# Feed-forward network in the attention steps instead of in the first stage

## The edit

The feed-forward network leaves project. Project now stores the turned normalised rows (xn_rows) in place of the gate, has two sets of buffers and PSUM banks for its projections, computes k and v in one matmul, and converts the integer weights on GpSimd at its end. In attend, each batch has 32 pieces of the network, 24 of one 128 x 512 hidden tile of gate or up, and 8 of the final 128 x 256 sums; each follows a slot's scores on TensorE and takes one use of the scores' ring of three banks. ScalarE reads a gate tile twice (tanh, and a copy of the half), an up tile once, and a sum twice; GpSimd multiplies and splits, silu(x) being x/2 + x/2 tanh(x/2). The output projection of the batch before moves to other slots. The normalised outputs are written in place on o_b, and the gate stays in gate_b without a trip through device memory.

```diff
@@ project: TensorE, one chunk @@
-                        for m in range(KH):
-                            if m == TURN and ahead:
-                                turn_xn(c + 1)
-                            gate_up(c, m, sub, large)
-                        if ahead:
-                            project_chunk(c + 1, 1 - sub)
-                        down(c, ahead, large)
+            def step(i, sub, ahead):
+                n = 2 * i + sub
+                pe.wait_ge(xn_t_done, KD * (n + 1))
+                pe.wait_ge(v_done, n - 1 + v0)
+                project_rows(0, sub)
+                if ahead(1):
+                    turn_xn(n + 1)
+                pe.wait_ge(low_done, R * (n - 1) + low0)
+                for r in range(1, R):
+                    project_rows(r, sub)
+                turn_v(n, sub)
...
@@ attend: where the pieces stand @@
+    PROJECT = {slot: (hq, t) for hq, slots in enumerate([(3, 5, 8, 10), (13, 16, 18, 19)]) for t, slot in enumerate(slots)}
+    PIECES = {}
+    for chunk, (rows, sums) in enumerate([((0, 2, 6, 11, 14, 21, 22, 24, 26, 27, 29, 30), (34, 35, 37, 38)),
+                                          ((39, 40, 42, 43, 45, 46, 48, 49, 51, 52, 54, 55), (60, 61, 62, 63))]):
+        PIECES |= {slot: (("gate", "up")[n % 2], chunk, n // 2) for n, slot in enumerate(rows)}
+        PIECES |= {slot: ("down", chunk, n) for n, slot in enumerate(sums)}
...
@@ attend: TensorE @@
+            def feed_forward(b, s, large):
+                kind, chunk, n = PIECES[s]
+                use = score_use(b, s, PER_GROUP)
+                pe.wait_ge(s_read, use + 1 - S_BANKS + read0)
+                bank = score_use(0, s, PER_GROUP) % S_BANKS
...
+                        products = [(part[:, m, tok], ffn_views(w_half, KD, KH)[2][:, m])
+                                    for m in range(KH) for part in (h_high, h_low)]
...
+                        products = [(ffn_views(w_half, KD, KH)[w][:, k, hid], part[:, k])
+                                    for k in range(KD) for part in (rows_high, rows_low)]
+                accumulate(out, products).then_inc(s_filled, 1)
...
+                    if s in PIECES:
+                        feed_forward(b, s, large)
...
@@ attend: ScalarE @@
+                    nc.scalar.activation(gate_tanh[:, n % 2], psum[:, bank], ACT.Tanh, scale=half)
+                    nc.scalar.activation(gate_half[:, n % 2], psum[:, bank], ACT.Copy, scale=half).then_inc(s_read, 1)
+                elif kind == "up":
+                    act.wait_ge(h_done, hidden - 1 + h0)
+                    nc.scalar.activation(up_part[:, n % 2], psum[:, bank], ACT.Copy,
+                                         scale=H_SCALE / XN_SCALE).then_inc(s_read, 1)
+                else:
...
+                    nc.scalar.activation(sum_tanh[:, n % 2], psum[:, bank, 0:dim], ACT.Tanh, scale=half)
+                    nc.scalar.activation(sum_half[:, n % 2], psum[:, bank, 0:dim], ACT.Copy,
+                                         scale=half).then_inc(s_read, 1)
...
@@ attend: GpSimd @@
+            def hidden_values(b, chunk, m):
+                n, buf = KH * (CHUNKS * b + chunk) + m, m % 2
+                pool.wait_ge(s_read, piece_use(b, ("up", chunk, m)) + 1 + read0)
+                nc.gpsimd.tensor_tensor(up_part[:, buf], up_part[:, buf], gate_half[:, buf],
+                                        ALU.mult).then_inc(h_step, 1)
+                pool.wait_ge(h_step, 4 * n + 1)
+                nc.gpsimd.tensor_tensor(gate_tanh[:, buf], gate_tanh[:, buf], up_part[:, buf],
+                                        ALU.mult).then_inc(h_step, 1)
+                pool.wait_ge(h_step, 4 * n + 2)
+                for out in (h_high, h_t):
+                    nc.gpsimd.tensor_tensor(out[:, m], gate_tanh[:, buf], up_part[:, buf], ALU.add).then_inc(h_step, 1)
+                pool.wait_ge(h_step, 4 * n + 4)
+                nc.gpsimd.tensor_tensor(h_low[:, m], h_t[:, m], h_high[:, m], ALU.subtract).then_inc(h_done, 1)
```

More of the change, by code:

```diff
@@ L33 @@
 SCORE_SCALE = HEAD_DIM ** -0.5
+EXACT = 128
+XN_SCALE = 2.0 ** 8
+H_SCALE = 2.0 ** -8
 TERMS = [(0, 0), (1, 0), (0, 1)]
@@ L173, in first_reductions, with project @@
                 self.reduce_max(dve, unit // self.UNITS, unit % self.UNITS, unit, use)
-def project(nc, psum, ident, maxima, x, w_q, w_k, w_v, w_gate_t, w_up_t, w_down_t, q_parts, k_parts, v_out, gate_out):
+def project(nc, psum, ident, maxima, x, w_q, w_k, w_v, w_gate_t, w_up_t, w_down_t, w_full, w_half, w_large,
+            q_parts, k_parts, v_out, xn_out):
     tokens, dim = x.shape
@@ L305, in project, with steps @@
-        QK_STORES = 4 * 16
-        turned0, xn_t0, v0, gate0, gate_up0, h0, h_low0, low0, down0 = 1, 1, 1, 4, 2 * KH, 2, 1, 1, 1
-        stored0 = 16
+        QK_STORES = R * 16
+        low0, v0, v_turned0, stored0 = R + 1, 2, 1, 16
         block = ctx.enter_context(nc.Block())
[L314 to L318, removed]
+        def steps(engine, step):
+            with engine.Fori(0, CHUNKS // 2 - 2) as i:
+                for sub in range(2):
+                    step(i, sub, lambda n: True)
+            for i in range(CHUNKS // 2 - 2, CHUNKS // 2):
+                for sub in range(2):
+                    step(i, sub, lambda n, c=2 * i + sub: c + n < CHUNKS)
@@ L320, in _, with proj_bank, proj_rows @@
+        def proj_bank(r, sub):
+            return 2 + R * sub + r
+        def proj_rows(r):
+            return slice(0, P) if r else K_ROWS
         @block.sync
         def _(sp):
-            sp.sem_inc(qk_stored, stored0)
+            for sub in range(2):
+                sp.sem_inc(qk_stored[sub], stored0)
+                sp.sem_inc(xn_stored[sub], stored0)
             sp.sem_inc(v_stored, stored0)
-            sp.sem_inc(gate_stored, stored0)
             for half in range(maxima.HALVES):
@@ L326, in _, with load_x @@
                 sp.sem_inc(maxima.max_in[half], maxima.MAX_IN0)
[L328 to L335, removed]
+            def load_x(n, sub):
+                sp.wait_ge(xn_done, n - 1)
+                sp.dma_start(x_t[:, sub], x_v[n]).then_inc(x_in[sub], 16)
@@ L336, in store_projections @@
                 sp.wait_ge(v_done, n + 1 + v0)
                 sp.dma_start(v_v[n], v_t[:]).then_inc(v_stored, 16)
[L339 to L355, removed]
+                if not ahead(3) and ahead(2):
+                    for other in range(2):
+                        sp.wait_ge(qk_stored[other], QK_STORES * (i + (other <= sub)) + stored0)
+                    sp.wait_ge(v_stored, 16 * (n + 1) + stored0)
+                    sp.wait_ge(maxima.ones_done, 2)
+                    maxima.load_step(sp, 0, 0)
@@ L431, in scale_projections @@
                 dve.wait_ge(tops_step, 7)
[L432 to L445, removed]
@@ L447, in pair @@
-            def pair(i, last):
-                for sub in range(2):
-                    c, ahead = 2 * i + sub, not (last and sub == 1)
-                    if ahead:
-                        normalise(c + 1, i + sub, 1 - sub)
-                    for m in range(KH):
-                        hidden_values(c, m)
-                    if ahead:
-                        split_projections(c + 1)
-            normalise(0, 0, 0)
-            scale_projections()
-            dve.wait_ge(ffn_weights_in, 3 * 16)
@@ new lines, in scale_projections, with step @@
+                nc.vector.tensor_scalar(wq[:], wq[:], balance[:, 0:1], 1.0 / XN_SCALE, ALU.mult,
+                                        ALU.mult).then_inc(proj_weights_scaled, 1)
+            def step(i, sub, ahead):
+                n = 2 * i + sub
+                split_projection(n, 0, sub)
+                if ahead(2):
+                    normalise(n + 2, sub)
+                if ahead(3):
+                    statistics(n + 3, i + 1 + sub, 1 - sub)
+                if not ahead(2) and ahead(1):
+                    dve.wait_ge(ffn_weights_in, 3 * 16)
+                    nc.vector.tensor_reduce(w_largest[:], w_int[:].rearrange("p w n -> p (w n)"), AX.X, ALU.max,
+                                            apply_absolute_value=True).then_inc(largest_done, 1)
+                for r in range(1, R):
+                    split_projection(n, r, sub)
@@ L467, in _ @@
+            statistics(0, 0, 0)
+            normalise(0, 0)
+            scale_projections()
+            statistics(1, 0, 1)
+            normalise(1, 1)
+            statistics(2, 1, 0)
+            steps(dve, step)
             dve.wait_ge(largest_turned, 1)
-            nc.vector.tensor_reduce(w_largest_all[:], psum[0:1, 7, 0:P], AX.X, ALU.max).then_inc(largest_done, 1)
+            nc.vector.tensor_reduce(w_largest_all[:], psum[0:1, 0, 0:P], AX.X, ALU.max).then_inc(largest_done, 1)
             dve.wait_ge(largest_done, 2)
@@ L498, in pair @@
-            def pair(i, last):
-                for sub in range(2):
-                    c, ahead = 2 * i + sub, not (last and sub == 1)
-                    if ahead:
```

(229 more changed lines are left out.)

353 lines of the change are left out of this document (145 added, 208 removed).

## The program it belongs to

```python
def reference(x, Wq, Wk, Wv, Wo, w_gate, w_up, w_down):   # x: 16 x 1024 x 256, float32
    xn = layernorm(x)
    # attention: 16 heads of 16, 4 groups of keys and values, no mask
    q, k, v = xn @ Wq, xn @ Wk, xn @ Wv
    weights = softmax(q k^T * 16 ** -0.5)
    s = (weights @ v) @ Wo
    # feed-forward network: hidden 768, integer weights (-127 to 127) times 1/127
    h = silu(xn @ wg.T) * (xn @ wu.T)
    g = silu(h @ wd.T)
    return x + s * g
```

## The kernel as it stood

| | before |
|---|---|
| time, median of 3 runs (lowest to highest) | 3501.47 us (3491.15 to 3502.1) |
| profiled execution: its own time / its span | 3487.81 us / 3485.9 us |
| mean granted clock of TensorE, share of full | 0.988 |
| PE busy, share of the span | 3330.9 us, 96% |
| DVE busy | 2938.9 us, 84% |
| ACT busy | 2473.0 us, 71% |
| POOL busy | 499.5 us, 14% |
| first stage, 100 to 400 us: PE / DVE / ACT / POOL busy of 300 us | 300.00 / 167.47 / 120.93 / 144.01 us |
| the same: DMA share, GB/s | 0.28, 84 |
| attention, 1800 to 2400 us: PE / DVE / ACT / POOL busy of 600 us | 583.47 / 568.19 / 491.52 / 33.02 us |
| the same: DMA share, GB/s | 0.24, 72 |

### One profiled run, no edit

One profiled execution on the slowest core, in us unless ns is written; L12 is line 12 of the kernel. 1 busy time (PEld: TensorE's weight loads), 2 busy tenths in 40 slices (PEclk: granted clock), 3 DMA queues, 4 the chain that ended last, 5 costly groups with the idle time before them and its releaser, 6 DMA issues.

```text
span 3485.9 us, 71873 instructions
## 1 busy us (share of the span) xinstructions
PE 3330.9 (96%) x21187; PEld 1095.0 (31%) x21187; DVE 2938.9 (84%) x3381; ACT 2473.0 (71%) x4770; POOL 499.5 (14%) x425
## 2 busy tenths in 40 slices
PE   7999999979999999999999999999999999999996
PEld 3555555532222222222222222222222222222222
DVE  5555555569999999999999999999899999999992
ACT  2444444428888878787878787878787878888785
POOL 3444444420000000001010101010101000000001
PEclk9999999979999999999999999999999999999998
DMA  3222222232222222222222222231312122222211
GB/s 102 81 81 80 84 83 84 83 79 60 59 82 61 79 64 74 63 74 63 79 62 85 63 74 77 65 97 44 93 48 90 54 86 59 86 59 82 61 55 48
DMA packets 323470, 253.22 MB, mean 73 GB/s; under 512 B 126848, under 2 KB 283776, under 8 KB 323200
## 3 DMA queue, kind: packets, MB, share of 16 engines
q1 hardware_dynamic: 323200, 249.56, 24.3%
HBM read 155.06 MB, written 93.32 MB: 71 GB/s over the span
## 4 chain that ended last, share of the span: by engine, by line
PE 60%; issue 6%; DVE 5%; ACT 3%; DMA 1%; SPq 1%; ACTq 1%; POOL 0%; DVEq 0%; POOLq 0%
PE psum L907 25%; PE psum L895 20%; PE psum L123 10%; DVE minus_max L152 5%; PE psum L917 3%; ACT o_sum L978 2%; PE psum L130 1%; ACT probs L987 1%; DMA q_stack<-max_parts 0%; SPq L101 0%; ACTq L986 0%; DMA outputs<-o_sum 0%; SPq L112 0%; DMA inv_wide<-inverses 0%; SPq L103 0%
## 5 line engine op out<-in xcount | busy, mean ns | idle before, releaser
L987 ACT ACTIVATE probs<-psum 128x512 f32<-128x512 f32 x4096 | 2138.1, 606 | 521.7 <-PE psum L895 521.5
L152 DVE TENSOR_REDUCE minus_max<-psum 128x1 f32<-128x1024 f32 x2048 | 2395.9, 1217 | 109.5 <-PE psum L123 84.5
L895 PE MATMUL psum<-q_stack,k_stack 50*128 50x512 f16 x4096 | 1192.8, 383 | 64.6 <-ACT probs L987 25.8
L907 PE MATMUL psum<-probs,v_ones 128*32 128x512 f32 x8192 | 1094.1, 606 | 12.8 <-ACT o_sum L978 2.7
L123 PE MATMUL psum<-k_stack,q_stack 48*128 48x512 f16 x4096 | 984.2, 387 | 30.0 <-DVE minus_max L152 17.4
L895 PEld LDWEIGHTS psum<-q_stack,k_stack 50*128 50x128 f16 x4096 | 294.6, 94 | 1152.7 <-ACT probs L987 966.7
L1065 POOL TENSOR_TENSOR o_norm_t<-o_b,inv_wide 128x1024 f32<-128x1024 f32 x32 | 75.4, 2357 | 2170.4 <-DMA inv_wide<-inverses 2170.4
L123 PEld LDWEIGHTS psum<-k_stack,q_stack 48*128 48x128 f16 x4096 | 219.4, 93 | 406.0 <-DVE minus_max L152 305.9
L442 DVE SCALAR_TENSOR_TENSOR h_t<-psum,silu_gate 128x512 f32<-128x512 f32 x192 | 132.8, 692 | 224.4 <-ACT silu_gate L673 224.4
L564 PE MATMUL psum<-xn_high,w_half 128*128 128x512 f16 x768 | 292.5, 381 | 8.6 <-issue 8.6
L564 PE MATMUL psum<-xn_low,w_half 128*128 128x512 f16 x768 | 292.1, 380 | 0.0
(11 more groups left out here) (70 smaller groups left out, 1307.9 us busy)
## 6 DMA issues: line engine op xcount, KB each, us to landing
q_stack<-q_parts SPq DMA_DIRECT2D x768, 64.0 KB, 2.4
outputs<-o_sum SPq DMA_DIRECT2D x128, 256.0 KB, 2.2
x_t<-x SPq DMA_DIRECT2D x32, 512.0 KB, 4.4
q_parts<-parts SPq DMA_DIRECT2D x64, 256.0 KB, 2.1
gate_rows<-gate_t SPq DMA_DIRECT2D x32, 512.0 KB, 3.1
x_b<-x SPq DMA_DIRECT2D x16, 1024.0 KB, 8.7
gate_b<-gate_rows SPq DMA_DIRECT2D x16, 1024.0 KB, 10.8
o_b<-outputs SPq DMA_DIRECT2D x64, 256.0 KB
```

The source lines that it names most:

```text
L152: self.nc.vector.tensor_reduce(self.minus_max[:, half, unit:unit + 1], self.psum[:, bank:bank + 2].rearrange("p a n -> p (a n)"), AX.X, AL ...
L895: pe.matmul(psum[:, n % S_BANKS], maxima.k_stack[rows, g, kt * P:(kt + 1) * P], maxima.q_stack[rows, g, half, HEAD_AT[j]], start=True, sto ...
L907: ins = pe.matmul(psum[32 * j:32 * j + 32, O_BANK], maxima.v_ones[:, g, kt], probs[:, kt % NR, HEAD_AT[j]], start=(kt == 0), stop=(kt == K ...
L987: nc.scalar.activation(probs[:, kt % NR, j], psum[:, (PER_GROUP * s + j) % S_BANKS], ACT.Exp, scale=SCORE_SCALE).then_inc(exp_done, 1)
```

## Expected

TensorE was to bound the first stage; in attention VectorE carried the batch, with three engines near full. First stage 340 us, 16 batches of 186 us and a tail of 25 gave 3341, near 3340 us, between 3210 and 3450 us.

## Measured

The edit cost 11.3% of the run time.

The changed kernel took 3891.87 us (median of 4 runs, 3886.15 to 3893.08) against 3496.63 us for the kernel before (median of 4 runs): a ratio of 1.1127, 95% interval 1.1101 to 1.1153. The profiled execution has a span of 3884.1 us.

The account below looks back on a forecast made before the run.

Parts of the forecast that it names:

- a second term: In attention, the time each of 32 pieces per batch adds after slack: 0.6 us, 20 us per batch.
- The first stage falls from 795 to 340 us: Before attention, 32 chunks bounded by TensorE take 8.5 us each instead of 21.9, saving 430 us, plus some 25 us.
- the 2 us of waits added to it: In the first stage, waits raise a chunk from about 6.5 us of TensorE work to 8.5 us.
- GpSimd's work, 6 us of a three-slot rhythm of 7.8 us, hides: In attention, GpSimd's five operations per hidden tile, 1157 ns each, fit into the three-slot rhythm and add no time.
- Each piece costs 0.6 us after slack, 20 us per batch: In attention, 32 pieces raise a batch from 166.6 us to 186 us.
- the rival that the prediction gave a price of 1.05 us: In attention, little hides: 32 pieces at 1.05 us make 200 us per batch and 3565 us; slower had chance 0.10.
- The first half of that rival's reason: In attention, TensorE in order holds scores and maxima behind each piece; the other half was ScalarE reading gate tiles twice.
- The gaps of TensorE: In attention, gaps of about 35 us per batch take in some 31 us of the pieces' products.
- ScalarE would have room: In attention, ScalarE has about 137 us per batch, copies included; the pieces' reads add about 24 us: 161 us.
- All three engines near full, therefore a loss per piece: In attention, VectorE, ScalarE and TensorE each fit in 170 us per batch but come near full, costing 0.6 us per piece.

Follow-up runs that it names:

- the light pieces: Kernel with the two loads a half-step earlier, each piece cut to one product and all five ScalarE reads of pieces to one column: 3296.99 us.

## Looking back

### Why the prediction was wrong

It forecast 3340 us and faster; the kernel took 3891.87 us, 11.3% slower than before.

The main cause of the slowdown is an order of two queues. GpSimd's list has the split of the next chunk's rows ahead of the gate tiles, and SyncE's list has the load of those rows behind waits of the same half-step (the maxima, the inverse sums), so that twice in a batch GpSimd, then ScalarE, then TensorE stand still for a transfer that could have been issued earlier. In 600 us of attention ScalarE waited 71.4 us for gate tiles, 26.7 us per batch, up to 18.1 us at once. With only the two loads issued a half-step earlier the kernel took 3500.49 us: 391 of the 395 us by which it had become slower. With the loads left late and GpSimd's gate tiles put ahead of the split it took 3699.42 us, as TensorE then waited for the rows instead. But 3500.49 us is still above the 3450 us that the prediction allowed: a second term, the cost of a piece, was too low as well.

The Trainium skill, "PSUM — Partial Sum Buffer", section "Engine vs sequencer instructions", calls the queues of ScalarE, VectorE and GpSimd strictly first in, first out; the trace agrees, since a gate tile whose sums ScalarE had read by 1818 us started on GpSimd at 1838.93 us, right behind the split.

Point by point:

- *The first stage falls from 795 to 340 us.* Right in kind, too careful in size. TensorE's 6.5 us of work per chunk was right (6.47 measured); the 2 us of waits added to it did not appear, though the DMA share rose to 0.92 in the stretch 50 to 150 us. Attention began at 286.0 us instead of 778.8 us.
- *GpSimd's work, 6 us of a three-slot rhythm of 7.8 us, hides.* This is the step that failed, and it cost 391 us. The amount was about right (6.4 us from the first of the five operations to the end of the last, in a rhythm of 8.7 us), but only the amount was checked, not what stands ahead of what in GpSimd's list and when its inputs arrive.
- *Each piece costs 0.6 us after slack, 20 us per batch.* Too low: with the stall removed, attention from the first score on took 3205.5 us against 2707.1 us, 31 us per batch or 0.97 us per piece, near the rival that the prediction gave a price of 1.05 us and too small a chance. The first half of that rival's reason, that TensorE in order holds scores and maxima behind a piece, is what the traces show; ScalarE's double reads of gate tiles were not it (tanh reads one column wide: 3472.47 us, 28 us less). The gaps of TensorE were put at 35 us per batch without a row that shows them, and they did not take in all of the products: cut from 192 to 32 per batch, the products gave back 11.9 us per batch (3310.79 us).
- *ScalarE would have room.* Right. With the early loads and all its reads of the pieces one column wide the kernel took 3475.40 us, 25 us less than with the early loads alone.
- *All three engines near full, therefore a loss per piece.* The loss is there, the reason is another. With the early loads, one product per piece and one-column reads the kernel still took 3296.99 us, and from piece to piece it was 2.88 us, where a slot was 2.39 us before. As its trace reads, a piece takes a use of a ring of three banks, so TensorE, in order, waits for ScalarE before its next score, and the maxima and the weighted values wait behind that score; no run tried the pieces with a bank of their own. A slot is one of the 64 steps of a batch, four score tiles and their exponentials. At 0.49 us by 32 this is 15.7 of the 31 us per batch; the products are 12. Some 3.4 of these 12 us stand at the turn of the batch loop (slots 63 to 2 took 17.1 us with the early loads, 13.8 us with one product per piece as well): there ScalarE, three times in 600 us, waited for nothing that the trace shows, 9.6 us together, and with one product it no longer did. Most of the rest stands in slots 3 to 20, where the output projection was given other slots: they took 57.6 us with the light pieces and 53.1 us in the kernel before, and three pieces explain 1.5 us of that. The move of the output projection was not tried by itself.

So the move was a trade of near-equal sums even without the stall: with the early loads attention began 491 us earlier and took 498 us longer than in the kernel before, and the span was 3493.2 us instead of 3485.9 us. The order of the queues added the remaining 391 us.

TensorE's clock has a part in these 391 us, which was not measured by itself. In one such stall, after a wait of 15.65 us, TensorE's 128 x 512 score matmuls took 0.61 us instead of 0.39, and the granted clock was 0.77 and 0.69 in the stretches around it, a mix of the levels 1.2 and 2.4 GHz, then 1.00 again (windows: stretch, busy of PE, PEld, DVE, ACT, POOL, clock, DMA share, GB/s):

```profile
1785.00:1817.00 32.00, 31.50 (x211) 8.43 (x211) 27.93 (x27) 27.84 (x55) 18.59 (x15) 1.00 0.24 68
1817.00:1838.00 21.00, 8.54 (x69) 3.18 (x68) 6.58 (x6) 5.45 (x12) 3.73 (x4) 0.77 0.19 53
1838.00:1850.00 12.00, 7.30 (x36) 2.74 (x36) 3.67 (x3) 5.26 (x12) 8.94 (x10) 0.69 0.01 3
1850.00:1870.00 20.00, 19.49 (x127) 5.54 (x125) 16.19 (x18) 15.44 (x32) 6.20 (x5) 1.00 0.32 84
```

The Trainium skill, "TensorE: Matmul & The Clock Gate", section "What's actually happening", has the idle array at 1.2 GHz and the busy one at 2.4 GHz; these rows agree. Over the whole run the mean clock was 0.932, and 0.976 with the early loads; before it was 0.988.

### What to carry to other kernels

When work is moved onto an engine that is nearly idle, check the order of its list and the time at which each input is issued, not only the sum of its busy time: one late load ahead of a small result that a busy engine needs can stop them all, as it did here for 391 us. Put a prefetch in the issuing queue at the place where its buffer becomes free, not behind waits of later work. And a guest in a ring of few buffers can cost a wait between producer and consumer even when it does almost no work (here 0.49 us each): price it by the measured slot with and without it, not by the gaps in the engine's busy time.

### What the runs showed of the hardware that was not expected

TensorE with large float32 matmuls was not held back by transfers at a DMA share of 0.92 and 284 GB/s: the chunks of the first stage ran at their 6.47 us of TensorE work. And two of ScalarE's reads of a single column, 0.18 us each, began 0.05 us apart (1942.99 and 1943.04 us), while reads of 512 columns, 0.60 us each, begin about 0.5 us apart: cut to one column, a read all but vanishes from ScalarE's list, and yet the kernel gained only 25 us by it.
